# Edge ranking and message sums of a two-layer graph network split into four runs over the edges, on one core

## What was changed

The edges are cut by column of the padded `dst` order into four runs (256, 512, 384 and 464 columns of 128 edges), and each run is sorted by `src` on its own, into its own region of the message array. Only the first run is ranked in the prologue; the ranks of the other three are made inside the message stage, between its steps. The rank of an edge is now made by TensorE on transposed ("turned") tiles: one bf16 matmul counts the edges before it in its tile, a second adds the tile's base, split into two parts, and VectorE copies the PSUM row under the mask. In the message stage, the windows of finished runs are loaded and summed in pairs of windows, six pairs in each body of eight steps, in bodies 14 to 23 and 28 to 52 (of 0 to 52). That is 420 windows; the four runs together have 612 windows (each run rounds up every block), and 192 stay in the sum stage behind the barrier. To free PSUM, `ps_filter` and `ps_hdst` have one buffer in place of two. VectorE classifies two message steps in one instruction, and writes the scatter's places later, beside the product. The two bf16 copies in the split of `h` move from GpSimd to ScalarE, the copying of the filters in DRAM goes by ScalarE's queue in four parts, weight loads move to SP, and the loading of `x_nodes` for later stages moves to the sum stage.

```diff
@@ -14,21 +14,45 @@
...
+PHASE_COLS = (256, 512, 384, 464)
+PHASES = len(PHASE_COLS)
+COL0 = tuple(sum(PHASE_COLS[:q]) for q in range(PHASES + 1))
+WIDE = max(PHASE_COLS)
+GAP = G4
+GROUPS = -(-COLS // P)
+LAST = COLS - (GROUPS - 1) * P
+GROUP0 = tuple(c // P for c in COL0[:PHASES]) + (GROUPS,)
+ROWS2 = 64 + NBU
+MID = 56
+REGION = tuple(P * COL0[q] + GAP * q for q in range(PHASES + 1))
+SPARE = REGION[PHASES]
+UNITS = 12
+
...
+def phase_units(q):
+
+    most = (P * PHASE_COLS[q] - NBLK) // G4 + NBLK
+    return -(-most // UNITS) * UNITS
...
+def count_columns(nc, tot, weights, b, marks, start, stop):
+
+    return nc.tensor.matmul(tot, weights[:, bass.ds(MID - b, ROWS2)], marks, start=start, stop=stop, skip_group_check=True)
+
...
+def rank_in_tile(nc, t, out, b, mask, base16):
+
+    nc.tensor.matmul(out, t.before16[:, :], mask, start=True, stop=False, skip_group_check=True)
+    return nc.tensor.matmul(out, t.pick[:, bass.ds(b, 1)].to_broadcast([ROWS2, P]), base16, start=False, stop=True, skip_group_check=True)
...
+    chain.then(v.tensor_scalar(t.base_i[0:64, 0:n], t.base_i[0:64, 0:n], 0x7FFFFF00, None, ALU.bitwise_and))
+    chain.then(v.tensor_scalar(t.base_i[64:ROWS2, 0:n], t.base_i[64:ROWS2, 0:n], 0xFF, None, ALU.bitwise_and))
+    return v.tensor_copy(t.base16[:, 0:n], t.base_i[:, 0:n])
...
@@ -209,281 +333,570 @@
...
+            def count(b):
+                pe.wait_ge(mask_ok, b + 1)
+                count_columns(nc, ps_tot[0][0:ROWS2, 0:C0], exact, b, masks[:, b, :], b == 0, b == NBU - 1).then_inc(counted, 1)
...
+                wait(pe, row_read, k)
+                nc.tensor.matmul(ps_rank[0:NBLK, 0:n], sel[:, :], dsts[:, k * 4 * P:k * 4 * P + n], start=True, stop=True).then_inc(row_made, 1)
+            pe.wait_ge(start_ready, 1)
+            nc.tensor.matmul(ps_small[:, 2, 64:64 + NBLK], start_col[:, 0:1].to_broadcast([NBLK, P]), t.ident[0:NBLK, 0:NBLK], start=True, stop=True).then_inc(dst_start_made, 1)
+            pe.wait_ge(base_ok, 1)
+            q, n1 = 4, 0
+            for b in range(NBU):
+                wait(pe, rank_ok, b - 1)
+                rank_in_tile(nc, t, ps_r[b % 2][:, 0:C0], b, masks[:, b, :], t.base16[:, 0:C0]).then_inc(rank_made, 1)
...
-                for k in range(3):
-                    v.tensor_scalar(fell[:, :], hi_src[:, :], t.bucket_ids[:, bass.ds(b + k, 1)], 0.0, ALU.is_lt, ALU.add,
-                                    accum_out=below["src"][:, bass.ds(b + k, 1)]).then_inc(below_step, 1)
-                    dve.wait_ge(below_step, b + (k + 1))
-            dve.wait_ge(sign_step, NBU + 1 - SPLIT)
-            chain.then(v.tensor_scalar(below["src"][:, SPLIT:NBU + 1], signs_src[:, SPLIT:NBU + 1], -0.5, COLS / 2.0, ALU.mult, ALU.add))
...
+            v.tensor_copy(t.flag[:, :], ps_small[:, 2, 0:1]).then_inc(flag_ok, 1)
+            dve.wait_ge(flag_ok, 1)
+            unordered = dve.value_load(t.flag[0:1, 0:1], min_val=0, max_val=ET)
...
+            high(0, GROUP0[1])
+            dve.wait_ge(hiT_made, 1)
+            v.tensor_copy(phase_cols(t.hi, 0), hiT16[:, 0:C0]).then_inc(hiT_ok, 1)
+            dve.wait_ge(hiT_ok, 1)
+            for b in range(NBU):
+                v.tensor_scalar(masks[:, b, :], phase_cols(t.hi, 0), t.bucket_ids[:, b:b + 1], None, ALU.is_equal).then_inc(mask_ok, 1)
...

+            for b in range(NBU):
+                dve.wait_ge(rank_made, b + 1)
+                wait(dve, rank_ok, b)
+                dve.sem_inc(t.ticks, 1)
+                v.copy_predicated(pos[:, :], masks[:, b, :].bitcast(U16), ps_r[b % 2][:, 0:C0]).then_inc(rank_ok, 1)
+            dve.wait_ge(meta_cols, 3)
...
+PAIRS = UNITS // 2
+HOST = {0: 0, 1: 1, 2: 2, 4: 3, 5: 4, 6: 5}
...
+NSTEP = NW2 // 2
...
+BODIES = NSTEP // BODY
+RANK = {1: (0, 7, 8), 2: (7, 14, 8), 3: (14, 27, 4)}
+COUNT = {2: (0, 7), 3: (7, 14)}
+SUM_BODIES = ((14, 24, 14), (28, BODIES, 18))
+HIDDEN = (BODIES - 18) * UNITS
+WRITES = {1: 1, 2: 2, 3: 4}
...
+def load_pair(nc, sp, t, z, k, x, unit0):
+
+    wait(sp, z.made, PAIRS * k + (x - 2))
+    rows = load_rows(nc, sp, t.regs_src, 0, UNITS * k + (2 * x + unit0), 2, REGION[PHASES] - G4)
+    for d in range(2):
+        sp.dma_start(z.msg[x % 3][:, d, :, :].rearrange("p k d -> p (k d)"),
+                     t.messages[bass.ds(rows[d], G4), :].rearrange("(p k) d -> p (k d)", p=P)).then_inc(z.loaded[x % 3], 16)
...
+
+    dve.wait_ge(z.local_ok, PAIRS * k + (x + 1))
+    wait(dve, z.made, PAIRS * k + (x - 1))
+    wide = [P, 2, STEP - 1, P]
+    nc.vector.tensor_tensor(z.member[x % 2][:, :, 0:STEP - 1, :], t.ids16[:, None, None, :].to_broadcast(wide),
+                            z.local[x % 3][:, :, 0:STEP - 1, None].to_broadcast(wide), ALU.is_equal).then_inc(z.member_ok, 1)
+
...
+def add_pair(nc, dve, t, z, k, x, unit0):
+
+    if x % 2 == 0:
+        z.at[:] = load_rows(nc, dve, t.regs_src, 1, UNITS * k + (2 * x + unit0), 4, (NBLK - 1) * MSG)
+    dve.wait_ge(z.made, PAIRS * k + (x + 1))
+    for d in range(2):
+        at = z.at[2 * (x % 2) + d]
+        wait(dve, z.added, 2 * PAIRS * k + (2 * x + d))
+        nc.vector.tensor_tensor(t.sums[:, bass.ds(at, D)], t.sums[:, bass.ds(at, D)], z.ps[x % 2][:, d * P:d * P + D], ALU.add).then_inc(z.added, 1)
...
+def total_pair(nc, pe, z, k, x):
+
+    pe.wait_ge(z.member_ok, PAIRS * k + (x + 1))
+    pe.wait_ge(z.member_act_ok, 2 * PAIRS * k + (2 * x + 2))
+    wait(pe, z.added, 2 * PAIRS * k + (2 * x - 2))
+    for d in range(2):
+        for c in range(STEP):
+            last = nc.tensor.matmul(z.ps[x % 2][:, d * P:d * P + D], z.member[x % 2][:, d, c, :], z.msg[x % 3][:, d, c, 0:D], start=(c == 0), stop=(c == STEP - 1))
+    last.then_inc(z.made, 1)

...
+        ps_rank = ps("ps_rank_late", [P, 4 * P])
...
+        ps_tot, ps_start = z.ps
+
+        posT = sb("posT", [P, WIDE])
+        masks, signs = ([sb(f"{x}{k}", [P, WIDE], BF16) for k in range(2)] for x in ("rank_mask", "sign_of"))
...
-            steps(sp, N, (0, load))
+                    sp.dma_start(meta[:, u, K * w:K * w + K, :], t.meta_by_dst[bass.ds(row, G2), :].rearrange("(p k) f -> p k f", p=P)).then_inc(loaded[u], 16)
+
+            def iteration(m, u, m0):
+                step(m * BODY, u, N, [(0, load)])
+                segment = sum_round(m0)
+                if segment is not None and u in HOST:
+                    shift, first, end = segment
+                    pair_step(m - shift, HOST[u], end, (0, lambda k, x: load_pair(nc, sp, t, z, k, x, 0)), first=first)
...
+            def at8():
+                store_phase(1)
+                store_tables(0)
+                store_tables(1)
+                sp.wait_ge(t.filters_in[1], 16)
+                sp.wait_ge(meta_stored, 16)
...
+            def at29():
+                sp.wait_ge(t.filters_in[3], 16)
+                sp.wait_ge(meta_stored, 64)
+                load_tables(3)
+                sp.wait_ge(tables_in, 192)
...
+            def iteration(m, u, m0):
+                j = m * BODY
+                ranking = [(q, (m - first) * n + u // (BODY // n), u // (BODY // n)) for q, first, n in rank_round(m0) if u % (BODY // n) == 0]
+                for q, b, x in ranking:
+                    rank_copy(q, b, x)
+                step(j, u, N, [(0, classify)])
+                for q, b, x in ranking:
+                    rank_mask(q, b, x)
+                step(j, u, N, [(LAG - 1, softplus)])
+                segment = sum_round(m0)
+                if segment is not None and u in HOST:
+                    shift, first, end = segment
+                    pair_step(m - shift, HOST[u], end, (2, lambda k, x: add_pair(nc, dve, t, z, k, x, 0)), (0, lambda k, x: locate_pair(nc, dve, t, z, k, x, 0)),
+                              (0, lambda k, x: classify_pair(nc, dve, t, z, k, x)), first=first)
+                step(j, u, N, [(LAG, rows_of), (LAG, product)])
...
+            def at7():
+                ranked(1)
+                places(2)
+                tables(0)
+                tables(1)
...
+            def rank(q, b, x):
+
+                if isinstance(b, int) and b < 1:
+                    return
+                n = PHASE_COLS[q]
+                pe.wait_ge(mask_ok[q], b)
+                wait(pe, rank_ok[q], b - 1)
+                if isinstance(b, int) and b == 1 and q > 1:
+                    pe.wait_ge(base_ok, q - 1)
+                    pe.wait_ge(meta_ok, WRITES[q - 1])
+                pe.sem_inc(t.ticks, 1)
+                rank_in_tile(nc, t, ps_rank[:, 0:n], b - 1, masks[(x - 1) % 2][:, 0:n], t.base16[:, 0:n]).then_inc(rank_made[q], 1)
...
+            def iteration(m, u, m0):
+                load_blocks(m * BODY, u)
+                step(m * BODY, u, N, [(LAG, second_filter), (1, transposes), (2, first_filter)])
+                for q, first, n in rank_round(m0):
+                    if u % (BODY // n) == 0:
+                        rank(q, (m - first) * n + u // (BODY // n), u // (BODY // n))
+                for q, first in count_round(m0):
```

(156 more changed lines are left out.)

1012 lines of the change are left out of this document (690 added, 322 removed).

## The program it belongs to

```python
def _L0_gnn_ref(x, f_ij, rcut_ij, idx_i, idx_j, ...):      # idx_i = src, idx_j = dst
    h = x @ W_in2f
    Wij = ssp(f_ij @ W_f1 + b_f1) @ W_f2 + b_f2            # ssp(x) = softplus(x) - LOG2
    Wij = Wij * rcut_ij[:, None]
    x_ij = h[idx_j] * Wij
    agg = jax.ops.segment_sum(x_ij, idx_i, num_segments=h.shape[0])
    return ssp(agg @ W_o1 + b_o1) @ W_o2 + b_o2
def _L1_gnn_ref(x, edge_index, edge_weight, ...):
    seg_max = jax.ops.segment_max(edge_weight, tgt, num_segments=N)
    ew = jnp.exp(edge_weight - seg_max[tgt])
    alpha = ew / jax.ops.segment_sum(ew, tgt, num_segments=N)[tgt]
    agg = _proj_normalize(jax.ops.segment_sum(alpha[:, None] * x[src], tgt, num_segments=N))
    comb = _proj_normalize(0.5 * (x @ W_self + b_self + agg @ W_nb + b_nb))
    return (comb - mu) / jnp.sqrt(var + LN_EPS) * gamma + beta
x = _layernorm(x + _L0_gnn_ref(x, edge_attr_20, edge_weight, src, dst, ...), axis=-1)
x = _layernorm(x + _L1_gnn_ref(x, edge_index, edge_weight, ...), axis=-1)
```

## Baseline

| | us |
|---|---|
| median of 3 runs | 5506.2 (5500.84 to 5516.22) |
| profiled execution, its own time | 5503.7 |
| its span in the profile | 5502.1 |
| PE busy | 3873.8 (70%) |
| DVE busy | 3460.9 (63%) |
| POOL busy | 3456.9 (63%) |
| ACT busy | 2318.1 (42%) |

### Profiler output for the unedited kernel

One profiled execution on the slowest core, in us unless ns is written; L12 is line 12 of the kernel. 1 busy time (PEld: TensorE's weight loads), 2 busy tenths in 40 slices (PEclk: granted clock), 3 DMA queues, 4 the chain that ended last, 5 costly groups with the idle time before them and its releaser, 6 DMA issues. The chain is left out here.

```text
span 5502.1 us, 122372 instructions
## 1 busy us (share of the span) xinstructions
PE 3873.8 (70%) x29142; PEld 3479.3 (63%) x29143; DVE 3460.9 (63%) x13278; ACT 2318.1 (42%) x5463; POOL 3456.9 (63%) x3537
## 2 busy tenths in 40 slices
PE   1105777877777777777699977777777777777772
PEld 1104666767776666667699766666666666666662
DVE  8996555555555555555688676565666666666657
ACT  3424555555555555555577532222222222222221
POOL 4604777777777777777100047777777777777771
PEclk9557888888889889888899878888888888888875
DMA  5002222222222222222688522222222222222242
GB/s 179 0 0 68 61 62 62 62 61 62 62 62 62 62 62 62 61 62 60 197 266 266 151 55 54 54 54 54 54 54 54 54 54 54 54 54 54 54 49 33
DMA packets 675814, 404.54 MB, mean 74 GB/s; under 512 B 541975, under 2 KB 561985, under 8 KB 675380
## 3 DMA queue, kind: packets, MB, share of 16 engines
q1 hardware_dynamic: 565668, 177.98, 15.2%
q0 software_dynamic: 110096, 225.97, 15.0%
HBM read 280.28 MB, written 139.81 MB: 76 GB/s over the span
## 5 line engine op out<-in xcount | busy, mean ns | idle before, releaser
L666 POOL DMA_INDIRECT messages<-msg,place x1708 | 1655.8, 969 | 756.5 <-issue 504.2
L979 POOL DMA_INDIRECT xg<-x_nodes,source x1708 | 1626.5, 952 | 530.2 <-issue 513.0
L1070 PE MATMUL ps_l<-xg,ewT 128*128 128x129 f32 x3416 | 597.2, 327 | 581.7 <-DMA xg<-x_nodes,source 554.9
L1070 PEld LDWEIGHTS ps_l<-xg,ewT 128*128 128x128 f32 x3416 | 500.6, 224 | 683.9 <-issue 683.7
L1112 ACT COPY ewT<-ps_ewT 128x512 f32<-128x512 f32 x427 | 249.9, 585 | 1540.4 <-PE ps_ewT L1060 1532.7
L611 PE MATMUL ps_filter<-weights,act 128*128 128x128 f32 x3416 | 549.2, 309 | 464.3 <-DVE act L560 461.0
L611 PEld LDWEIGHTS ps_filter<-weights,act 128*128 128x128 f32 x3416 | 457.4, 208 | 590.7 <-DVE act L560 588.9
L1051 PE MATMUL ps_w<-ident,meta_l 128*128 128x128 f32 x3416 | 758.2, 350 | 8.8 <-DVE other L1007 8.8
L1051 PEld LDWEIGHTS ps_w<-ident,meta_l 128*128 128x128 f32 x3416 | 668.9, 243 | 48.3 <-DVE other L1007 9.2
L553 DVE TENSOR_TENSOR place<-outside,meta 128x4 int32<-128x4 f32 x427 | 73.7, 173 | 903.9 <-DMA messages<-msg,place 903.4
L592 PE MATMUL ps_pre<-filtT,w 128*128 128x128 f32 x3416 | 589.6, 327 | 0.0
(11 more groups left out here) (262 smaller groups left out, 6695.2 us busy)
## 6 DMA issues: line engine op xcount, KB each, us to landing
msg_in<-messages SPq DMA_DIRECT2D x451, 258.0 KB, 3.2
messages<-msg,place POOLq DMA_INDIRECT x1708
xg<-x_nodes,source POOLq DMA_INDIRECT x1708
f_ones<-filters_by_dst SPq DMA_DIRECT2D x854, 20.0 KB
filters_by_dst<-in_edge_attr SPq DMA_DIRECT2D x1, 16160.0 KB, 61.8
meta<-meta_by_dst SPq DMA_DIRECT2D x854, 4.0 KB
meta_l<-meta_by_dst SPq DMA_DIRECT2D x854, 4.0 KB
x_nodes<-in_x SPq DMA_DIRECT2D x4, 832.0 KB, 11.6
```

Source lines behind the costliest of these rows:

```text
L666: pool.indirect_dma_start(t.messages, bass.IndirectOffsetOnAxis(ap=place[u][:, k:k + 1], axis=0), msg[u][:, k, :], None).then_inc(scattere ...
L979: pool.indirect_dma_start(xg[u][:, k, 0:D], None, t.x1_dram, bass.IndirectOffsetOnAxis(ap=source[u][:, k:k + 1], axis=0)).then_inc(gathere ...
L1070: last = nc.tensor.matmul(ps_sum[b][:, at:at + MSG], share[b][:, k, :], xg[u][:, k, :], start=(k % K == 0), stop=(k % K == K - 1))
```

## A guess before measuring

Three serial stages: a VectorE-bound prologue, a message stage paced by GpSimd's scatters (by TensorE once sums join), and a TensorE-busy sum stage. 5506 - 278 - 229 + 150 = 5149 us; predicted 5150, range 5020 to 5290.

## Timing with the edit

The kernel now needs 4.8% less time.

The changed kernel takes 5242.8 us (median of 4 runs, 5240.9 to 5246.3), the kernel before 5510.1 us beside it. The ratio is 0.952, with a 95% interval of 0.950 to 0.953: 267 us faster. That lies inside the stated range, but 93 us above the predicted 5150.

What follows compares the result with a forecast made beforehand.

Steps and rivals of the forecast that it cites:

- the stated range: Whole kernel: 5020 to 5290 us around 5150, with chances 0.96 faster, 0.01 within 0.3%, 0.03 slower.
- 190 us to the first scatter: Prologue: shrinks from 468 us to an estimated 190, minus 278, as only the 256-column first run is ranked there.
- 15 us beside the sums' own 137: Message stage: stops between runs cost about 15 us and the sums in 280 steps 137, together plus 150.
- 5.55 us per step: Message stage, 280 steps with sums: TensorE needs about 5.4 us, above the scatters' 5.1; 5.55 taken with in-order waits.
- The 3.9 us per step: Message stage before sums: TensorE's work per step at full clock, from 1690 us busy over 2160 at clock 0.88.
- the risk: Message stage: single PSUM buffers and in-order sums stretch the 280 steps above 6.9 us, eating 507 us; chance slower 0.03.
- the danger that the prediction named: Message stage: sums in the same in-order queues, with single PSUM buffers; at 7.0 us per step the time is 5540.
- 205 us for the 192 windows: Sum stage: 192 windows at 0.96 us are 185 us, about 205 with two-pair buffers, against 434 before: minus 229.
- -278, +150 and -229: Forecast changes in us of prologue, message stage and sum stage, taking 5506 to 5149.

## Afterwards

### Why the direction was right and the size 93 us off

**The cause of the gain.** Two things together. The first scatter starts 264 us earlier, because only 256 of 1616 columns are ranked ahead of it, in 50 rounds of a 443 ns copy where scan and copy took 3.8 and 2.1 us. And 420 of the 612 windows are summed inside the message stage for 0.27 us each, where they cost 1.33 us each behind the barrier. With these windows put back behind it the kernel took 5689.2 us, 446 us more and slower than the 5509.6 of the kernel before beside it. By its spans the earlier start still gives 264 us there. Against it stand 214 us for the 161 windows that four runs add, about 150 us because the other 451 windows cost 1.33 in place of 1.00 us each, and 92 us of a slower message stage. So as written the change pays only by hiding the sums, and the runs are what makes this possible; the last two terms are costs of how it is written, and early ranks without them were not tried.

**The prologue.** The prediction said 190 us to the first scatter; it is 205. Right to 15 us.

**The message stage.** The prediction started from the old pace of 5.1 us per step, set by the scatters. That base was wrong. With no sums in it the new stage took 2268 us, against 2176 before: 5.31 us per step, so 92 us of the 206 by which this stage grew were there before any sum was added, where the prediction had put 15 us beside the sums' own 137. The cause is a detail of the change that the prediction passed over, the comparison for two steps in one 128x1024 instruction of 1.22 us. Beside it a scatter lasts up to 2.0 us, and in the kernel without sums in this stage the scatters above 1.05 us added up to 103 us over 0.96 us each. With that instruction split into eight, the step of the stretch from 300 to 700 us fell from 5.28 to 5.05 us and the mean scatter from 1018 to 963 ns. One such scatter of the changed kernel, its neighbours, and VectorE at the same time:

```profile
689.43 0.96 POOL L1363 DMA_INDIRECT messages<-msg,place  x1 [0.30 <-issue]
690.70 1.78 POOL L1363 DMA_INDIRECT messages<-msg,place  x1 [0.30 <-issue]
692.78 0.96 POOL L1363 DMA_INDIRECT messages<-msg,place  x1 [0.30 <-issue]
```

```profile
690.42 1.23 DVE L1053 TENSOR_TENSOR member<-ids,local 128x1024 bf16<-128x1024 bf16 x1
```

The scatter starts 0.28 us into the comparison and ends 0.83 us after it, the greater part of a whole scatter, as if its work had begun only when the comparison was over. It is not one case alone: between 1600 and 2200 us 49 scatters start in the first 0.75 us of such a comparison, and each of them ends 0.83 or 0.84 us after it. The 7 that were already running when a comparison began last 0.96 us. The page "SBUF — State Buffer" of the Trainium skill (section "SBUF: two separate sides") calls the port pair that VectorE and GpSimd share an exclusive lock, which whichever starts first holds for the whole instruction; a VectorE instruction with two SBUF inputs takes it too, against a GpSimd operation that reads SBUF. The trace and the split agree for the scatter that comes second. In the other order no wait shows: beside a scatter that is already running the comparison still takes 1.22 to 1.25 us. The split changed two things at once, the length of the instruction and its form (one SBUF tensor and a scalar in place of two tensors), so it doesn't show which of them matters.

**The steps with sums.** The message stage works in bodies of eight steps; in 35 of the bodies, 280 steps, six of the eight steps host a pair of windows. The prediction made TensorE the limit, 5.55 us per step in the mean of the 280 with 1.45 us of sum matmuls in it; measured are 5.77. The size was nearly right, the mechanism was wrong, and the nearness is luck. The 3.9 us per step that the prediction called TensorE's work at full clock is the busy time at the granted 0.88. At a clock of 1.00 TensorE was busy 4.8 us per step there with the sums in it (499 us in 104 steps) and 3.3 without, less than the 5.1 of the scatters, so TensorE's work gives no longer step at all. With four buffers of `hdst` in place of two the kernel took 5178.4 us, 64 us less, and the step 5.44 us, with the same work on TensorE. So the first limit was a loop through two in-order queues. ScalarE's copy of `hdst` (the gathered rows of `h`, out of PSUM) waited for VectorE's product of the round before; 2.4 us of ScalarE's copy and activations and 3.9 us of VectorE's softplus, sums and product then ran one after the other, 6.3 us in a step that hosts a pair, and 4.2 in one that hosts none. With two of the four matmuls of each of these windows left out instead the kernel took 5281.6 us, not less but 39 us more; TensorE's granted clock fell from 1.00 to 0.91 of the 2.4 GHz. Of the two PSUM buffers given up, which the prediction named as the risk, that of the filter network (`ps_filter`) shows as a wait of TensorE for the product too (100.6 us in 600), but it was not tried by itself. The loop is a mild form of the danger that the prediction named, in-order queues with the sums in them: it had feared 6.9 us and more in every one of the 280 steps.

**The order of limits.** Splitting the comparison alone gave 22 us in the medians; on top of the four buffers it gave 74. In the changed kernel the bodies with sums take 5.77 us per step by the loop and could go at 5.44 by the scatters, so faster scatters there only wait longer. With four buffers and the split comparison together the kernel took 5104.7 us.

**The sum stage.** The prediction said 205 us for the 192 windows, and took the old stage for 434 us, a gain of 229. From the end of the last scatter to the last window sum the stage went from 462 to 277, a gain of 185. The term that was mis-sized is the price of a window, 1.39 us in place of 1.07. Its base was low as well: the prediction divided 434 us by all 451 windows, but 3238 of the 3608 matmuls lie in those 434 us, and from first to last matmul the old windows took 449 us, 1.00 each. The kernel before had eight single buffers for loaded windows and the new one has three pairs, that is six, each freed two at a time. With six pairs in this stage the windows ran in 225 in place of 266 us (1.17 us each), and the kernel took 5205.6 us.

**The sum of it.** In the order first scatter, message stage, sum stage, forecast were -278, +150 and -229, together -357; by the spans it is -264, +206, -185 and -18 in stages that the change doesn't touch, together -261. The two wrong terms, 56 and 44 us, lie on the same side: both took the old pace for the new code. (The forecast's own 137 us for the 280 steps fits a base of 5.06 us; from the 5.1 that it names it would be 126.) The -18 was not looked into; between the runs made here the time behind the sum stage varies by about as much (2376 us in the changed kernel, 2392 with the comparison split alone, 2394 in the kernel before).

### What to carry to other kernels

When work is moved into a stage that another engine paces, add up the loops, not only the busy times: follow each wait of one in-order queue on another until it comes back to where it began, with the moved instructions in their places, because a second buffer that was enough at 5.1 us per step isn't when the producer's and the consumer's work together make 6.3. Then look at the form of what was rewritten on the way: a wider instruction that saves time on its own engine (here one of 1.22 us for eight) can lengthen the scatters of a neighbour that sets the pace. And price a sort cut into runs with everything it brings along: here the earlier start (264 us) was more than used up by added windows, dearer windows and a slower pace as long as the sums stayed behind the barrier, and what made it pay was the summing that it lets start early.

### What the runs showed of the hardware that was not expected

- Between 1600 and 2200 us of the changed kernel every indirect DMA of GpSimd that starts within the first 0.75 us of a 128x1024 bf16 comparison of 1.22 us on VectorE lasts 1.4 to 2.0 us in place of 0.96 and ends 0.83 or 0.84 us after the comparison (49 of 49); one that is already running keeps its 0.96 us. The comparison as eight 128x128 instructions with a scalar operand leaves the mean at 963 ns (from 300 to 700 us). A scatter that starts in the first 0.75 us of the 128x768 comparison of the sums (0.96 us) lasts 1.1 to 1.7 us and also ends 0.83 or 0.84 us after it (19 of 19).
- Taking matmuls out of a stage in which TensorE wasn't the limit went with a lower clock and a slower stage: the granted clock went from 1.00 to 0.91, and the step from 5.77 to 5.91 us. The page "TensorE: Matmul & The Clock Gate" of the Trainium skill, section "Part 1: The HAM clock gate (the "warmup" mystery)", has the clock set by how busy TensorE has been recently; the two rows agree in direction, with 499 us busy in 600 at a clock of 1.00 and 470 at 0.91.
